# Gate and up projections by Strassen's seven products, and a biased copy of the query bank

**Profiler page.** How to read it: one execution, slowest core, us unless ns; L and a number is a source line. 1 busy time by engine, 2 the same in 40 slices (tenths; PEclk the granted TensorE clock), 3 DMA queues, 4 the chain that set the end, 5 groups by cost and what they waited for, 6 DMA issues and landing times.

```text
span 4700.1 us, 60674 instructions; the slowest of 8 cores (4690.1 to 4700.1 us)
## 1 busy us (share of the span) xinstructions
PE 4530.1 (96%) x24576; PEld 2203.4 (47%) x24576; DVE 1116.9 (24%) x1675; ACT 1209.0 (26%) x1108; POOL 134.7 (3%) x246
## 2 busy tenths in 40 slices
PE   7999999988888888999999999999999999999998
PEld 3444444455555554544444444444444444444444
DVE  1112566633333324520000000000000011111121
ACT  0000000066666673332222222222222210211112
POOL 1000000000000000000000000000000000000000
PEclk9999999999999999999999999999999999999999
DMA  9531322262222223333433422332223264746456
GB/s 161 107 78 64 77 74 78 67 121 68 56 64 72 58 78 139 122 110 101 143 129 126 146 99 92 108 102 98 92 90 102 98 204 181 248 179 235 168 210 222
DMA packets 185887, 559.85 MB, mean 119 GB/s; under 512 B 13840, under 2 KB 110224, under 8 KB 149136
## 3 DMA queue, kind: packets, MB, share of 16 engines
q0 software_dynamic: 50976, 251.77, 20.1%
q1 hardware_dynamic: 134640, 304.21, 18.6%
HBM read 498.88 MB, written 107.48 MB: 129 GB/s over the span
## 4 chain that ended last, share of the span: by engine, by line
PE 92%; DVE 4%; DMA 2%; issue 1%; ACT 0%; DVEq 0%; POOL 0%; SPq 0%; ACTq 0%; POOLq 0%
PE gps L728 19%; PE ups L728 19%; PE y2p L776 19%; PE pk L592 10%; PE pv L551 9%; PE py L714 5%; PE pq L657 5%; PE avp L642 4%; PE sps L611 3%; DVE p L794 1%; DVE p L795 1%; DVE p L793 1%; DMA xo<-xT 1%; DMA bvs<-bv 1%; DMA xr<-xown 0%
## 5 line engine op out<-in xcount | busy, mean ns | idle before, releaser
L728 PE MATMUL gps<-y,wgu 128*128 128x512 bf16 x4096 | 904.9, 379 | 1.7 <-ACT y L981 1.7
L728 PE MATMUL ups<-y,wgu 128*128 128x512 bf16 x4096 | 904.9, 379 | 0.0
L776 PE MATMUL y2p<-wdc,hq 128*128 128x512 bf16 x4096 | 884.2, 379 | 0.0
L975 ACT ACTIVATE P<-sps 128x1024 bf16<-128x1024 f32 (+3 forms) x640 | 562.6, 895 | 278.4 <-PE sps L611 264.4
L728 PEld LDWEIGHTS gps<-y,wgu 128*128 128x128 bf16 x4096 | 400.3, 98 | 485.1 <-issue 1.9
L728 PEld LDWEIGHTS ups<-y,wgu 128*128 128x128 bf16 x4096 | 401.2, 98 | 482.9
L776 PEld LDWEIGHTS y2p<-wdc,hq 128*128 128x128 bf16 x4096 | 400.8, 98 | 483.3
L924 DVE SCALAR_TENSOR_TENSOR hst<-ups,usc_sb,gsl 128x1024 bf16<-128x1024 f32 x128 | 164.3, 1283 | 1604.8 <-PE ups L728 1585.7
L1066 ACT ACTIVATE gsl<-gps,gsc_sb 128x1024 bf16<-128x1024 f32 x128 | 142.6, 1114 | 1079.3 <-PE gps L728 1079.3
L642 PE MATMUL avp<-Vb,P 128*128 128x129 bf16 x4352 | 363.6, 221 | 41.1 <-DVE P L877 20.3
L642 PEld LDWEIGHTS avp<-Vb,P 128*128 128x128 bf16 x4352 | 301.2, 98 | 190.4 <-issue 54.5
(11 more groups left out here) (79 smaller groups left out, 2119.1 us busy)
## 6 DMA issues: line engine op xcount, KB each, us to landing
hq<-h_sp SPq DMA_DIRECT2D x52, 2048.0 KB, 8.9
stg<-gw POOLq DMA_DIRECT2D x64, 1024.0 KB, 5.8
stg<-uw POOLq DMA_DIRECT2D x64, 1024.0 KB, 5.1
stg<-dw POOLq DMA_DIRECT2D x64, 1024.0 KB, 6.5
h_sp<-hst SPq DMA_DIRECT2D x128, 256.0 KB, 2.1
v_sp<-vst SPq DMA_DIRECT2D x32, 528.0 KB, 3.7
Vb<-v_sp SPq DMA_DIRECT2D x32, 528.0 KB, 7.6
k_sp<-kst SPq DMA_DIRECT2D x64, 256.0 KB, 2.4
```

What stands on the lines that cost most here:

```text
L728: mm = E.matmul(acc[:, c * 512:(c + 1) * 512], w[:, f, :], y1[:, th * 8 + c * 4:th * 8 + c * 4 + 4, f, :], start=(f == 0), stop=(f == 15))
L776: mm = E.matmul(y2p[bank][:], hq[q][:, i, k * 128:(k + 1) * 128], w[:, i % 8, :], start=(q == 0 and i == 0), stop=(q == 3 and i == 15))
L975: E.activation(P[g % 4][:, :, c0:512], sps[g % 2][:, :, c0:512], AF.Exp, scale=SCALE).then_inc(s_exp, 1)
```

**Starting point.**

| what | value |
|---|---|
| three timed runs | 4944.99, 4702.70, 5564.72 us |
| profiled execution, its own time | 4702.75 us |
| its span on the slowest core | 4700.1 us (cores 4690.1 to 4700.1) |
| busy PE / DVE / ACT / POOL | 4530.1 / 1116.9 / 1209.0 / 134.7 us |
| chain of waits by engine | PE 92%, DVE 4%, DMA 2%, issue 1% |
| chain by line, largest | gate L728 19%, up L728 19%, down L776 19%, K L592 10%, V L551 9% |
| granted TensorE clock, all cores | 0.994 to 0.995 |

**Task.**

```python
def attn(x):                               # x: 4 x 4096 x 2048, 16 heads of 128, causal, rotary q and k
    q, k, v = split(x @ w_qkv.T + b_qkv)
    return softmax(mask(rope(q) @ rope(k).T / sqrt(128))) @ v @ w_out.T + b_out
def ffn(y):                                # int32 weights 0..255, I = 8192
    Wg, Wu, Wd = [(w - 128.0) * s[:, None] for w, s in ((gate_w, gs), (up_w, us), (down_w, ds))]
    return (silu(y @ Wg.T) * (y @ Wu.T)) @ Wd.T
x = layernorm(x + attn(x)); x = layernorm(x + ffn(x))
```

**Modification.** Gate and up now take two feature blocks at once as rows, two halves of the 2048 inputs, and two halves of the tokens (for token quarters tq = 0, 1 of each half): a 2 x 2 by 2 x 2 block product, formed by Strassen's seven products of 8 matmuls each in place of eight. VectorE makes the five sums of weight blocks for every pair (`weight_sums`) and, once, the ten sums of y halves (`half_sum`). The products go round all eight PSUM banks. ScalarE opens the four f32 results of each iteration in SBUF with products 2 and 5, VectorE adds the other five products onto them with eight adds. SiLU and the multiplication work on the results in SBUF. Only four down-weight blocks and one quarter of the first token group are now fetched before the end of gate and up. In attention the query bank is freed by one biased copy into SBUF, and the rotary products read the copy. Buffers of the output projection have moved; the residual rows have three buffers, and the second is loaded at the end of attention.

```diff
+ORD = [2, 5, 3, 4, 1, 6, 7]
+A_SUM = {1: ((0, 0), (1, 1), 1), 2: ((1, 0), (1, 1), 1), 5: ((0, 0), (0, 1), 1), 6: ((1, 0), (0, 0), -1),
+         7: ((0, 1), (1, 1), -1)}
+A_ONE = {3: (0, 0), 4: (1, 1)}
+B_SUM = {3: ((0, 1), (1, 1), -1), 4: ((1, 0), (0, 0), -1), 1: ((0, 0), (1, 1), 1), 6: ((0, 0), (0, 1), 1),
+         7: ((1, 0), (1, 1), 1)}
+B_ONE = {2: (0, 0), 5: (1, 1)}
+OPENS = {2: (((1, 0), 1.0), ((1, 1), -1.0)), 5: (((0, 1), 1.0), ((0, 0), -1.0))}
+ADDS = {3: ((0, 1), (1, 1)), 4: ((0, 0), (1, 0)), 1: ((0, 0), (1, 1)), 6: ((1, 1),), 7: ((0, 0),)}
+QUADS = [(0, 1), (1, 0), (1, 1), (0, 0)]
+NIT = 128
...
+    JOBS = [(kind, 2 * ip + i) for ip in range(32) for kind in "gu" for i in range(2)]
+    JOBS += [("d", k) for k in range(64)]
...
     def sync_gateup(E):
+        for ip in range(32):
+            if ip == 31:
+                for k in range(8):
+                    E.wait_ge(s_hst[k], 16 * 31)
+                E.wait_ge(s_m, 7 * (NIT - 2))
+                load_h(E, 0, 0)
+            for tq in range(2):
+                for k, (i, th) in enumerate(QUADS):
+                    E.wait_ge(s_h, 4 * (2 * ip + tq) + k + 1)
+                    E.dma_start(out=h_sp[2 * th + tq, :, 2 * ip + i, :], in_=gsl[tq][k][:]).then_inc(s_hst[4 * tq + k], 16)
...
+    def product_used(E, n):
+        it, pos = n // 7, n % 7
+        if pos < 2:
+            E.wait_ge(s_ma, 2 * it + pos + 1)
+        else:
+            E.wait_ge(s_md, 5 * it + pos - 1)
...
     def tensor_gateup(E):
+        for it in range(NIT):
+            mi, tq = it // 2, it % 2
+            if tq == 0:
+                E.wait_ge(s_ws, mi + 1)
+            for pos, p in enumerate(ORD):
+                n = 7 * it + pos
+                if n >= 8:
+                    product_used(E, n - 8)
+                elif n == 0:
+                    E.wait_ge(s_avT, 32)
+                    E.wait_ge(s_fm, 16)
+                elif n == 1:
+                    transposes(E, 15)
+                    E.wait_ge(s_fm, 32)
+                elif n == 2:
+                    E.wait_ge(s_y, 32)
+                if p in B_ONE:
+                    y = yq[B_ONE[p][0]][B_ONE[p][1]]
+                else:
+                    y = rs[p]
+                    if mi == 0:
+                        E.wait_ge(s_rsum, 5 * tq + pos - 1)
+                for f in range(8):
+                    if p in A_ONE:
+                        w = wrow[mi % 2][A_ONE[p][0]][:, 8 * A_ONE[p][1] + f, :]
+                    else:
+                        w = wsum[mi % 2][p][:, f, :]
+                    mm = E.matmul(mp[n % 8][:], w, y[:, f, tq * 512:(tq + 1) * 512], start=(f == 0), stop=(f == 7))
+                mm.then_inc(s_m, 1)
...
     def rope_q(E, h, c):
-        rope_products(E, pq[:], bq[:, h:h + 1], tao[:, cols], tbo[:, cols], 512).then_inc(s_qmul, 1)
+        E.tensor_scalar(qf[:], pq[:], bq[:, h:h + 1], None, ALU.add).then_inc(s_qf, 1)
+        E.wait_ge(s_qf, i + 1)
+        E.tensor_mul(p1[:, 0:512], qf[:], tao[:, cols])
+        E.tensor_mul(p2[0:64, 0:512], qf[64:128], tbo[64:128, cols])
+        E.tensor_mul(p2[64:128, 0:512], qf[0:64], tbo[0:64, cols]).then_inc(s_qmul, 1)
...
+    def weight_sums(E, mi):
+        E.wait_ge(s_cv, JOB[("gu"[mi % 2], 2 * (mi // 2) + 1)] + 1)
...
+        for p, (a, b, sign) in A_SUM.items():
+            a, b = [wrow[mi % 2][i][:, 8 * j:8 * j + 8, :] for i, j in (a, b)]
+            op = E.tensor_tensor(wsum[mi % 2][p][:], a, b, ALU.add if sign > 0 else ALU.subtract)
+        op.then_inc(s_ws, 1)
+
+    def half_sum(E, p, tq):
+        a, b, sign = B_SUM[p]
+        t = slice(tq * 512, (tq + 1) * 512)
+        a, b = [yq[j][k][:, :, t] for j, k in (a, b)]
+        E.tensor_tensor(rs[p][:, :, t], a, b, ALU.add if sign > 0 else ALU.subtract).then_inc(s_rsum, 1)
+
     def vector_gateup(E):
+        E.wait_ge(s_fm, 32)
+        E.wait_ge(s_py, 32)
+        for p in ORD[2:]:
+            half_sum(E, p, 0)
+        for it in range(NIT):
+            mi, tq = it // 2, it % 2
+            ip, up = mi // 2, mi % 2
+            for pos, p in enumerate(ORD[2:]):
+                if it == 0:
+                    half_sum(E, p, 1)
+                E.wait_ge(s_m, 7 * it + pos + 3)
+                if pos == 0:
+                    E.wait_ge(s_ma, 2 * it + 2)
+                elif pos >= 2:
+                    E.wait_ge(s_md, 5 * it + pos)
+                for q in ADDS[p]:
+                    c = acc[it % 2][q]
+                    op = E.tensor_add(c[:], mp[(7 * it + pos + 2) % 8][:], c[:])
+                op.then_inc(s_md, 1)
+            if tq == 0 and mi + 1 < 64:
+                weight_sums(E, mi + 1)
+            if up:
+                E.wait_ge(s_md, 5 * it + 5)
+                for k, q in enumerate(QUADS):
+                    E.wait_ge(s_gsl, 4 * (2 * ip + tq) + k + 1)
+                    ic = 2 * ip + q[0]
+                    E.scalar_tensor_tensor(gsl[tq][k][:], acc[it % 2][q][:], usc[:, ic:ic + 1], gsl[tq][k][:],
+                                           ALU.mult, ALU.mult).then_inc(s_h, 1)
...
     def scalar_gateup(E):
+        for it in range(NIT):
...
+            if it >= 1 and (it - 1) // 2 % 2 == 0:
+                silus(E, it - 1)
...
+            for pos, p in enumerate(ORD[:2]):
+                E.wait_ge(s_m, 7 * it + pos + 1)
+                for q, sign in OPENS[p]:
+                    op = E.activation(acc[it % 2][q][:], mp[(7 * it + pos) % 8][:], AF.Copy, scale=sign)
+                op.then_inc(s_ma, 1)
+            if tq == 0:
+                if mi + 1 < 64:
+                    for i in range(2):
+                        convert(E, "gu"[(mi + 1) % 2], 2 * ((mi + 1) // 2) + i)
+                else:
+                    for k in range(4):
+                        convert(E, "d", k)
```

More of the change, by code:

```diff
@@ L123, in build_program @@
            at("wq_even", 144, [128, 16, 128], BF16)]
+    qf = at("qf", 148, [128, 512], F32)
     P = [at(f"P{i}", 152 + 2 * i, [128, 2, 512], BF16) for i in range(4)]
@@ L130, in build_program, with xr_slot @@
     bo = at("bo_sb", 160, [128, C], F32)
-    xr = [at(f"xr{i}", kb, [128, C], F32) for i, kb in enumerate((16, 24, 176, 184))]
-    def xr_of(tb):
-        return xr[tb if tb < 2 else 2 + tb % 2]
+    xr = [at(f"xr{i}", kb, [128, C], F32) for i, kb in enumerate((144, 184, 176))]
+    def xr_slot(tb):
+        return 0 if tb == 0 else 1 if tb % 2 else 2
     y1n = [at(f"y1n{i}", 192 + 4 * i, [128, C], BF16) for i in range(2)]
     avT = [at(f"avT{i}", kb, [128, 16, 128], BF16) for i, kb in enumerate((200, 168, 172))]
-    y1 = at("y1", 0, [128, 16, 16, 128], BF16)
+    yq = [[at(f"yq{j}{k}", kb, [128, 8, 1024], BF16) for k, kb in enumerate(pair)]
+          for j, pair in enumerate(((0, 32), (16, 48)))]
     stg = [at(f"stg{i}", 128 + 8 * i, [128, 2048], I32) for i in range(2)]
-    wgu = [at(f"wgu{i}", kb, [128, 16, 128], BF16) for i, kb in enumerate((168, 172, 200, 192))]
-    gsl = [at(f"gsl{i}", 160 + 2 * i, [128, 1024], BF16) for i in range(2)]
-    hst = [at(f"hst{i}", 164 + 2 * i, [128, 1024], BF16) for i in range(2)]
+    rs = {p: at(f"rs{p}", kb, [128, 8, 1024], BF16) for p, kb in ((3, 64), (4, 80), (1, 96), (6, 112), (7, 162))}
+    wrow = [[at(f"wrow{i}{k}", kb + 4 * k, [128, 16, 128], BF16) for k in range(2)] for i, kb in enumerate((144, 32))]
+    wsum = [{p: at(f"wsum{i}{p}", kb, [128, 8, 128], BF16) for p, kb in zip(A_SUM, kbs)}
+            for i, kbs in enumerate(((152, 154, 156, 158, 160), (40, 42, 44, 46, 194)))]
+    acc = [{q: at(f"acc{i}{q[0]}{q[1]}", 178 + 8 * i + 2 * k, [128, 512], F32) for k, q in enumerate(QUADS)}
+           for i in range(2)]
+    gsl = [[at(f"gsl{tq}{k}", 196 + 4 * tq + k, [128, 512], BF16) for k in range(4)] for tq in range(2)]
     wdc = [at(f"wdc{i}", kb, [128, 8, 512], BF16)
-           for i, kb in enumerate([64 + 8 * k for k in range(8)] + [8 * k for k in range(4)])]
+           for i, kb in enumerate((16, 24, 96, 104, 112, 120, 0, 8, 64, 72, 80, 88))]
     hq = [at(f"hq{i}", kb, [128, 16, 512], BF16) for i, kb in enumerate((144, 176, 32, 48))]
@@ L152, in build_program @@
     yfs = at("yfs", 172, [128, 512], F32)
-    row = [at(f"row{i}", 3 * i, [128, 1536], BF16) for i in range(4)]
-    ost = [at(f"ost{i}", 12 + 8 * i, [128, C], F32) for i in range(2)]
+    row = [at(f"row{i}", 64 + 3 * i, [128, 1536], BF16) for i in range(4)]
+    ost = [at(f"ost{i}", 76 + 8 * i, [128, C], F32) for i in range(2)]
     with ExitStack() as ps:
@@ L168, in build_program @@
     with ExitStack() as ps:
[L169 to L174, removed]
         yb = [ps.enter_context(nc.psum_tensor(f"y2p{i}", [128, 512], F32)) for i in range(8)]
     y2p = [yb[6], yb[7], yb[0], yb[1], yb[2], yb[3], yb[4], yb[5]]
+    mp = y2p
     s_cast = sem("const_cast_loaded")
@@ L210, in build_program @@
     s_q = sem("q_matmuls_done")
+    s_qf = sem("q_biased")
     s_qmul = sem("q_rope_products_done")
@@ L216, in build_program @@
     s_bo = sem("bo_loaded")
```

(127 more changed lines are left out.)

**After the run.** Change in run time: -3.7%.

The kernel takes 0.9628 of the time before (95% interval 0.9615 to 0.9642): 4524.8 to 4528.8 us against 4702.6 to 4702.7. The profiled execution took 4524.81 us, its slowest core 4523.2.

A forecast was written before the change was run, and what follows sets the result against it. The prediction took gate and up to be bound by TensorE alone. It summed 4703 - 221 (fewer matmuls) + 20 (start) + 15 (end) - 50 (query copy) = 4467 us, stated as 4470, between 4425 and 4550.

The forecast's parts named there:

- the end of gate and up: Start of the down stage: twelve down blocks must still be loaded and converted within the first group, costing 15 us.
- the query copy: Attention: query bank free after one operation rather than three of 745 ns; most of TensorE's 65.9 us waits go, 50 us.
- Main cause: Gate and up, bound by TensorE alone: 7168 matmuls in place of 8192 take 221 us off the path.
- The new work hides: Gate and up: VectorE's 35 us and ScalarE's 23 us fit into four iterations' 48.4 us, with no steady waits.
- The path to a slower kernel: Gate and up: waits stretch VectorE's 35 us beyond 58 per four iterations, TensorE waits for banks; about 4800 us; slower: 0.03.
- The start of gate and up: First iterations: transposes' wait about 9 us, ten half sums, second pair's conversion and sums some 10 us more: 20 us.
- the -221: Gate and up: 1024 matmuls fewer at 0.216 us each, 221 us off the path.

**Why the prediction was right in its mechanism and too large in its gain.**

The kernel got 177 us faster where 236 were forecast, because two steps of the forecast were mis-sized: the end of gate and up, put at 15 us, cost 45.8, and the query copy, put at 50 us, gave 27.4.

**Main cause, right.** The kernel is faster, by 3.7%, because gate and up do 7168 matmuls in place of 8192 in a stage that TensorE alone paces: the stage went from 1770.9 to 1564.7 us. Shown: with one of the seven products formed a second time, so that the 1024 matmuls are back and all else stays, the stage grew by 218.5 us and the kernel was slower than before the change (4734 us against 4696, medians of cores 0 to 3).

**The new work hides, right.** VectorE was put at 35 us and ScalarE at 23 us of the 48.4 us of four iterations (56 matmuls each), with no steady waits. VectorE's operations took 686, 683 and 746 ns where 691, 693 and 745 were used, and TensorE waited for no bank in the whole stage; VectorE's adds were idle 489 us waiting for products. The path to a slower kernel, VectorE stretched beyond 58 us, did not come near.

**The start of gate and up, right in size, in part by luck.** It was put at 20 us on top of the -221. The output projection (to the first product) got 6.9 us longer and gate and up 206.2 us shorter: 199.3 in all, so the start cost 21.7 us. The forecast had the transposes of the last token block wait for its norm, 9 us. They did not: the product before them waited, 6.7 us, for the first pair's weight sums, which VectorE makes only after that norm and which the forecast did not name. The half sums (4.5 us) and the second pair's weight sums (5.4 us) came to the 10 us given for them. A half sum was put at 2.3 us, "if the bf16 add scales"; in proportion to the columns, the 693 ns of a sum of 1024 would give 2.8 us for 4096. It took 2.28, since some 150 ns of each sum do not grow with the columns (estimate, from 683 ns at 1024 and 2283 at 4096).

**The end of gate and up, mis-sized.** The term said that twelve down blocks must be loaded and converted within the first group: 15 us, with no time given for a load. The down stage got 45.8 us longer. 39.1 us of it are waits of TensorE, 24.5 for converted weights and 14.6 for a quarter of h, and most of the rest is a lower granted clock between them (0.68 to 0.98 over the first 100 us). What failed is the time of the loads: four of the five blocks of 1 MB in the chain of waits took 13 to 15 us, while the transfers were full for 60 us (share 0.99 to 1.00, 330 to 340 GB/s). The trace of the kernel before had shown this: at the same place its transfers were as full (0.98 to 1.00, 328 to 348 GB/s) and a block landed in 15.4 us, against 6.5 over the whole kernel; only TensorE did not wait, because its first sixteen blocks were there. At 15 us a load and two staging buffers, twelve blocks take about 90 us (estimate), and the first group's 256 matmuls only 55. With the loads of the twelve blocks left out, and their conversions kept, the stage got 33 to 37 us shorter (cores 4 to 7), and on one of these cores the waits fell from 37.3 to 5.4 us. Freeing the early buffers for the seven products' operands is thus a cost of the change, about a fifth of what gate and up gained.

**The query copy, mis-sized.** The term said that most of the 65.9 us of waits for the bank go, 50 us. All of them went, but attention got only 27.4 us shorter, and undoing the copy alone cost 26.7 us. The bank comes free after one operation in place of three, yet the chain on VectorE as a whole has grown by an operation, and the next diagonal masks stand behind it in VectorE's program: TensorE waited for the mask 29 times more, 30 us in all, and 5 us longer for the scaled results of the heads. With the last quarter's products moved behind the next head's first masks, the waits for the mask fell by 23 us and the kernel took 4486 to 4488 us, 40 us less. The forecast counted the wait that the copy removes and did not ask what VectorE does next at that point.

**The sum.** -221 + 20 + 15 - 50 = -236 against -176.9: 31 us of the difference are the end of gate and up, 23 the copy, 2 the start, and 4 lie in the first stages, which the change does not touch; the eight cores of the changed kernel's execution differ there by more (first scores at 935 to 944 us).

**What to carry to other kernels.**

Taking matmuls away pays in full where TensorE alone paces a stage and the sums that replace them fit into the other engines' idle time with enough banks between them; the bill comes at the stage's two ends, in what can no longer be fetched ahead. Before a prefetch is given up, look in the trace of the kernel at hand at the place where the loads will then be needed: there the transfers can be full already, with nobody waiting. Add up the bytes that fall into that stretch, and divide by the rate at which the trace shows the transfers full; do not go by the time of one load in a quiet stretch. When a bank is freed earlier by splitting an operation, look at what the same engine's program does next: the rest of the chain can stand in front of somebody else's work.

**What the runs showed of the hardware that was not expected.**

A short wait of TensorE can cost more than itself. At a head's end in the changed kernel it stood still for 1.53 us (start us, us, operation; in brackets the idle time before it and what ended it):

```profile
1105.73 0.27 PE L661 MATMUL avp<-Vb,P 128*128 128x129 bf16 x2 [1.53 <-DVE P L907]
```

and the granted clock of the stretches around it (its window; us, then busy time of PE, PEld, DVE, ACT, POOL; then granted clock, DMA share, GB/s) was

```profile
1102.00:1106.00 4.00, 2.32 (x20) 1.21 (x18) 3.66 (x8) 1.97 (x3) 0.53 (x1) 1.00 0.45 46
1106.00:1110.00 4.00, 3.67 (x21) 2.07 (x21) 1.39 (x6) 0.76 (x2) 0.00 (x0) 0.66 1.02 276
1110.00:1114.00 4.00, 3.64 (x26) 1.99 (x25) 0.97 (x4) 2.44 (x3) 0.00 (x0) 0.91 0.21 82
1114.00:1118.00 4.00, 3.32 (x36) 2.29 (x34) 3.77 (x9) 2.55 (x4) 0.00 (x0) 1.00 0.22 66
```

0.66 right behind it, so for most of that stretch the lower level of 1.2 GHz, and the full 2.4 GHz again in the window from 1114 us. With the rest of the copy's chain moved behind the next head's masks, the same place has no such wait and 1.00 throughout:

```profile
1100.00:1104.00 4.00, 3.85 (x38) 2.47 (x37) 3.10 (x10) 2.36 (x4) 0.53 (x1) 1.00 0.48 49
1104.00:1108.00 4.00, 3.64 (x28) 1.96 (x27) 2.81 (x8) 2.66 (x3) 0.00 (x0) 1.00 0.98 140
```

It does not happen each time. Of the fifteen waits of 1.1 to 2.3 us at the ends of heads, six were followed by such a stretch (0.57 to 0.59 over 4 us, from 1107, 1206, 1257, 1308, 1506 and 1704 us) and nine were not. Two of equal length, 1.53 us each, ended at 1256.16 and at 1357.85 us, and this came behind them:

```profile
1257.00:1261.00 4.00, 4.00 (x20) 2.01 (x18) 1.05 (x4) 1.10 (x2) 0.00 (x0) 0.57 0.97 272
...
1358.00:1362.00 4.00, 3.66 (x31) 2.16 (x30) 1.50 (x6) 1.41 (x2) 0.00 (x0) 1.00 0.98 238
```

What decides between them no run here shows. The six stretches cost about 10 us (estimate: a good 0.4 of 4 us each), of the 14.4 us of busy time by which the gain of that run exceeded the 26 us of waits that went; the other 4 us are not accounted for.
